# Scores of the first two steps among a batch's front products, first-group copies by pairs of heads, and two late projections moved to steps 2 and 4

### What does this kernel compute?

```python
# x: (8, 1024, 256)   adj: (1024, 1024)   B, N, D = 8, 1024, 256   H = 8   HD = 32
y = einsum('nm,bmd->bnd', adj, x)
x = layernorm(x + einsum('bnd,do->bno', y, weight) + bias)

q = (x @ Wq + bq).reshape(b, n, H, HD)
k = (x @ Wk + bk).reshape(b, n, H, HD)
v = (x @ Wv + bv).reshape(b, n, H, HD)
scores = einsum('bqhd,bkhd->bhqk', q, k) / sqrt(HD)
scores = scores + (1.0 - adj)[None, None, :, :] * -1e9
attn = softmax(scores, axis=-1)
out = einsum('bhqk,bkhd->bqhd', attn, v).reshape(b, n, d) @ Wo + bo
x = layernorm(x + out)
```

### What does the change do?

The queues copy pair by pair of heads: both halves of heads 0 and 1 first, and then both halves of heads 2 and 3. Score 0 stands behind the second value product, and score 1 behind unit 4; their masks and exps stand in the fronts of VectorE and ScalarE. The four value products share banks 2 and 3. Unit 6 moves from step 0 to step 2 and unit 7 from step 1 to step 4, on all three engines behind the mask or exp and the turn or copy of that step; units 6 and 7 exchange their banks (6 and 7).

```diff
--- before.py
+++ after.py
@@ -478,6 +478,7 @@
     ACT_ONLY = HG - 1
     RING_BANK, RING = 4, 3
     O_BANK = 7
+    AHEAD = 2
     with ExitStack() as ctx:
         q_parts = sb(ctx, "q_parts", [P, HEADS, N], F32R)
@@ -585,7 +586,9 @@
         qk_banks = [ring_bank("recip", SETS - 1), O_BANK, ring_bank("proj", NT - 2), ring_bank("proj", NT - 1),
-                    RING_BANK, RING_BANK + 1, O_BANK, RING_BANK + 2]
+                    RING_BANK, RING_BANK + 1, RING_BANK + 2, O_BANK]
+
+        v_banks = [2, 3, 2, 3]
         def taken_before(bank, f):
@@ -603,10 +606,7 @@
-        late = {0: (QF - 2,), 1: (QF - 1,)}
-        late_low = {0: (QF - 3,), 1: (QF - 2, QF - 1)}
-
-
+        late = {2: (QF - 2,), 4: (QF - 1,)}
         def wait_placed(engine, head, batches):
             if head < HG:
@@ -625,10 +625,12 @@
         def place_first(queue, placed, b, which):
-            for half in range(HALVES):
-                queue.wait_ge(qk_lo_ready, at(b, QF, 2 * half + which + 1))
-                for hh in range(HG):
-                    place_rows(queue, placed, 0, hh, which, slice(half * BANK, (half + 1) * BANK))
+            for pair in range(HG // 2):
+                for half in range(HALVES):
+                    if pair == 0:
+                        queue.wait_ge(qk_lo_ready, at(b, QF, 2 * half + which + 1))
+                    for hh in (2 * pair, 2 * pair + 1):
+                        place_rows(queue, placed, 0, hh, which, slice(half * BANK, (half + 1) * BANK))
         def at(b, per, n):
@@ -743,6 +745,13 @@
                                psum[:, qk_banks[f], :], ACT.Identity, bias=b_cols[:, which, g:g + 1]) \
                    .then_inc(qk_hi_ready, 1)
+            def exponentiate(b, i):
+                act.wait_ge(masked, at(b, STEPS, i + 1))
+                if i >= 2:
+                    act.wait_ge(turned, at(b, 2 * STEPS, 2 * (i - 1)))
+                act.activation(probs[:, i % 2], slot(i), ACT.Exp, bias=far[:, i:i + 1], scale=-1.0,
+                               accum_out=sums[:, i // HG, i % HG:i % HG + 1]).then_inc(probs_ready, 1)
+
             def front(b, after=None):
                 if after is None:
@@ -754,8 +763,10 @@
                     qk_high(b, f)
                 if after is not None:
                     roots(after)
-                for f in range(4, QF - 2):
-                    qk_high(b, f)
+                exponentiate(b, 0)
+                qk_high(b, 4)
+                qk_high(b, 5)
+                exponentiate(b, 1)
             def roots(b):
                 act.wait_ge(moments_ready, b + 1)
@@ -783,13 +794,6 @@
                     act.activation(probsT_of(s)[:, hh, TPH:NT, :].rearrange("p k q -> p (k q)"),
                                    psum[:, ring_bank("odd", i), :], ACT.Copy).then_inc(act_taken, 1)
-                def exponentiate(i):
-                    act.wait_ge(masked, at(b, STEPS, i + 1))
-                    if i >= 2:
-                        act.wait_ge(turned, at(b, 2 * STEPS, 2 * (i - 1)))
-                    act.activation(probs[:, i % 2], slot(i), ACT.Exp, bias=far[:, i:i + 1], scale=-1.0,
-                                   accum_out=sums[:, i // HG, i % HG:i % HG + 1]).then_inc(probs_ready, 1)
-
                 def take_recip(s):
                     act.wait_ge(recip_turned, at(b, SETS, s + 1))
                     if s >= 2:
@@ -800,12 +804,12 @@
                 for i in range(STEPS + T_LAG):
                     if i >= T_LAG:
                         take_even(i - T_LAG)
+                    if i >= T_LAG and (i - T_LAG) % HG == ACT_ONLY:
+                        take_odd(i - T_LAG)
+                    if AHEAD <= i < STEPS:
+                        exponentiate(b, i)
                     for f in late.get(i, ()):
                         qk_high(b, f)
-                    if i >= T_LAG and (i - T_LAG) % HG == ACT_ONLY:
-                        take_odd(i - T_LAG)
-                    if i < STEPS:
-                        exponentiate(i)
                     if i >= R_LAG and (i - R_LAG) % HG == 0:
                         take_recip((i - R_LAG) // HG)
                     if i >= STEPS and not last:
@@ -838,7 +842,7 @@
             def values(b, f):
                 dve.wait_ge(v_done, at(b, VF, f + 1))
-                dve.tensor_tensor(v[:, 2 * f:2 * f + 2, :], psum[:, f, :].rearrange("p (t d) -> p t d", t=2),
+                dve.tensor_tensor(v[:, 2 * f:2 * f + 2, :], psum[:, v_banks[f], :].rearrange("p (t d) -> p t d", t=2),
                                   b_rows[:, 0:1, :].broadcast_to([P, 2, D]), ALU.add).then_inc(v_ready, 1)
             def statistics(b, t):
@@ -860,14 +864,22 @@
                     ins = dve.bn_aggr(moments[:, t, :], stats[:, t, :])
                 ins.then_inc(moments_ready, 1)
+            def add_mask(b, i):
+                dve.wait_ge(mask_ready, MASK_PARTS)
+                dve.wait_ge(scores_done, at(b, STEPS, i + 1))
+                dve.sem_inc(passed, 1)
+                dve.tensor_tensor_reduce(slot(i), slot(i), mask[:, i // HG % NT, :], 1.0, FAR, ALU.add, ALU.min,
+                                         far[:, i:i + 1]).then_inc(masked, 1)
+
+            def first_steps(b):
+                add_mask(b, 0)
+                values(b, 2)
+                values(b, 3)
+                qk_low(b, 4)
+                add_mask(b, 1)
+                qk_low(b, 5)
+
             def attention(b, last):
-                def add_mask(i):
-                    dve.wait_ge(mask_ready, MASK_PARTS)
-                    dve.wait_ge(scores_done, at(b, STEPS, i + 1))
-                    dve.sem_inc(passed, 1)
-                    dve.tensor_tensor_reduce(slot(i), slot(i), mask[:, i // HG % NT, :], 1.0, FAR, ALU.add, ALU.min,
-                                             far[:, i:i + 1]).then_inc(masked, 1)
-
                 def take_odd(i):
                     s, hh = divmod(i, HG)
@@ -905,16 +917,16 @@
                 for i in range(STEPS + T_LAG):
                     if i >= O_LAG and (i - O_LAG) % HG == 0:
                         output((i - O_LAG) // HG)
-                    if i < STEPS:
-                        add_mask(i)
-                    for f in late_low.get(i, ()):
-                        qk_low(b, f)
+                    if AHEAD <= i < STEPS:
+                        add_mask(b, i)
                     if i > W_LAG + HG * (SETS - NT) and (i - W_LAG - 1) % HG == 0:
                         residual((i - W_LAG - 1) // HG - (SETS - NT))
                     if i % HG == 0 and i >= HG:
                         reciprocals(i // HG - 1)
                     if i >= T_LAG and (i - T_LAG) % HG != ACT_ONLY:
                         take_odd(i - T_LAG)
+                    for f in late.get(i, ()):
+                        qk_low(b, f)
                     if i >= S_LAG + HG * (SETS - NT) and (i - S_LAG) % HG == 0:
                         statistics(b, (i - S_LAG) // HG - (SETS - NT))
                 output(SETS - 2)
@@ -940,17 +952,15 @@
                     values(b + 1, 1)
                 scale_and_shift(b)
                 if not last:
-                    values(b + 1, 2)
-                    values(b + 1, 3)
-                    qk_low(b + 1, 4)
+                    first_steps(b + 1)
             for f in range(XF):
                 x1_low(0, f)
             for f in range(4):
                 qk_low(0, f)
-            for f in range(VF):
+            for f in range(2):
                 values(0, f)
-            qk_low(0, 4)
+            first_steps(0)
             for b in range(B - 1):
                 attention(b, False)
             attention(B - 1, True)
@@ -1006,35 +1016,42 @@
             def project_v(b, f):
                 pe.wait_ge(x1T_lo_ready, at(b, XF, DC * (f // 2 + 1)))
+                if f >= 2:
+                    pe.wait_ge(v_ready, at(b, VF, f - 1))
                 for t in range(2):
                     cols = slice((2 * f + t) * P, (2 * f + t + 1) * P)
-                    ins = rows_by_weight(f, slice(t * D, (t + 1) * D),
+                    ins = rows_by_weight(v_banks[f], slice(t * D, (t + 1) * D),
                                          lambda dc: (fT_hi[:, dc, cols], fT_lo[:, dc, cols]), WV)
                 ins.then_inc(v_done, 1)
+
+            def score(b, i):
+                s, hh = divmod(i, HG)
+                head, qt = HG * (s // NT) + hh, s % NT
+                if i % (HG * NT) < HG:
+                    wait_placed(pe, head, b + 1)
+                if i == 0:
+                    pe.wait_ge(x1T_lo_ready, at(b, XF, XF))
+                elif i == 1:
+                    pe.wait_ge(v_ready, at(b, VF, VF))
+                else:
+                    pe.wait_ge(probs_ready, at(b, STEPS, i - 1))
+                for half in range(HALVES):
+                    ins = pe.matmul(psum[:, 2 * (i % 2) + half, :], q_parts[0:PARTS * HD, head, qt * P:(qt + 1) * P],
```

(33 more changed lines are left out.)

### What does the profiler show before the change?

How to read it: one execution, slowest core, us unless ns; L and a number is a source line. 1 busy time by engine, 2 the same in 40 slices (tenths; PEclk the granted TensorE clock), 3 DMA queues, 4 the chain that set the end, 5 groups by cost and what they waited for, 6 DMA issues and landing times.

```text
span 1512.9 us, 40079 instructions
## 1 busy us (share of the span) xinstructions
PE 1453.9 (96%) x15936; PEld 1221.8 (81%) x15936; DVE 1160.8 (77%) x2420; ACT 1092.9 (72%) x2002; POOL 355.8 (24%) x549
## 2 busy tenths in 40 slices
PE   7999997999999999999999999999999999999996
PEld 6888886788878887888788878887888878887885
DVE  5544345788879887888698868886888688878886
ACT  4221211699779986998699859985998599868985
POOL 5232430221142114211421142114211421133111
PEclk9999999999999999999999999999999999999998
DMA  6112223700071007200630054003600360026000
GB/s 212 57 56 73 94 83 94 185 2 2 2 192 61 2 2 173 80 2 2 153 100 2 2 132 120 2 2 90 163 2 2 83 170 2 2 64 162 2 2 29
DMA packets 70818, 100.67 MB, mean 67 GB/s; under 512 B 10609, under 2 KB 53233, under 8 KB 70641
## 3 DMA queue, kind: packets, MB, share of 16 engines
q1 hardware_dynamic: 64496, 85.62, 20.9%
q0 software_dynamic: 6144, 12.60, 3.3%
HBM read 31.07 MB, written 16.78 MB: 32 GB/s over the span
## 4 chain that ended last, share of the span: by engine, by line
PE 69%; SPq 5%; ACT 3%; DVE 2%; DMA 2%; issue 1%; POOL 0%; DVEq 0%; POOLq 0%
PE psum L1059 27%; PE psum L1034 19%; PE psum L1080 17%; SPq L622 5%; PE psum L1003 2%; PE psum L994 2%; DMA q_parts<-probsT 2%; ACT probs L790 2%; PE psum L971 1%; PE psum L1066 1%; DVE psum L868 1%; DVE probsT L881 1%; DVE probsT L834 0%; ACT probsT L742 0%; ACT probsT L783 0%
## 5 line engine op out<-in xcount | busy, mean ns | idle before, releaser
L868 DVE CUSTOM_DVE_ANT_0 psum<-psum,mask 128x1024 f32<-128x1024 f32 x512 | 628.7, 1228 | 130.2 <-issue 112.9
L790 ACT ACTIVATE probs<-psum,far 128x1024 f32<-128x1024 f32 x512 | 572.6, 1118 | 61.8 <-DVE far L868 55.4
L1059 PE MATMUL psum<-ident,probs 128*128 128x128 f32 x4096 | 533.0, 272 | 0.5
L1059 PEld LDWEIGHTS psum<-ident,probs 128*128 128x128 f32 x4096 | 472.8, 140 | 68.7 <-issue 21.2
L1034 PE MATMUL psum<-k_parts,q_parts 96*128 96x512 f32 x1024 | 365.9, 438 | 21.9 <-DMA q_parts<-probsT 10.8
L776 ACT ACTIVATE probsT<-psum 128x512 f32<-128x512 f32 x512 | 304.8, 595 | 28.5 <-PE psum L1059 26.6
L1080 PE MATMUL psum<-probsT,v 128*32 128x128 f32 x8192 | 276.7, 276 | 3.1 <-ACT probsT L783 3.1
L881 DVE COPY probsT<-psum 128x512 f32<-128x512 f32 x384 | 260.0, 677 | 0.0
L1080 PEld LDWEIGHTS psum<-probsT,v 128*32 128x32 f32 x8192 | 208.2, 109 | 45.6 <-issue 44.3
L1034 PEld LDWEIGHTS psum<-k_parts,q_parts 96*128 96x128 f32 x1024 | 154.1, 189 | 83.7 <-issue 55.4
L697 POOL TENSOR_TENSOR recip_wide<-recip,ones 128x128 f32<-128x128 f32 x128 | 51.3, 401 | 638.1 <-DVE recip L886 638.1
(11 more groups left out here) (90 smaller groups left out, 1623.6 us busy)
## 6 DMA issues: line engine op xcount, KB each, us to landing
q_parts<-probsT SPq DMA_DIRECT2D x192, 64.0 KB, 2.9
k_parts<-probsT POOLq DMA_DIRECT2D x192, 64.0 KB, 2.7
q_parts<-q_staged SPq DMA_DIRECT2D x96, 128.0 KB, 2.9
k_parts<-x SPq DMA_DIRECT2D x96, 128.0 KB, 2.7
xin<-in_x SPq DMA_DIRECT2D x8, 1024.0 KB, 6.3
x_rows<-h SPq DMA_DIRECT2D x8, 1024.0 KB, 8.5
x<-x_rows SPq DMA_DIRECT2D x8, 1024.0 KB, 7.5
h<-x_rows SPq DMA_DIRECT2D x8, 1024.0 KB, 5.9
```

The source lines that it names most:

```text
L790: act.activation(probs[:, i % 2], slot(i), ACT.Exp, bias=far[:, i:i + 1], scale=-1.0, accum_out=sums[:, i // HG, i % HG:i % HG + 1]).then_ ...
L868: dve.tensor_tensor_reduce(slot(i), slot(i), mask[:, i // HG % NT, :], 1.0, FAR, ALU.add, ALU.min, far[:, i:i + 1]).then_inc(masked, 1)
L1059: ins = pe.transpose(psum[:, ring_bank(kind, i), t * P:(t + 1) * P], probs[:, i % 2, kt * P:(kt + 1) * P], ident[:])
```

### How long did it take before?

| what | value |
|---|---|
| time, median of 3 runs | 1515.66 us (1512.3 to 1519.46) |
| the profiled execution | 1514.68 us, its span 1512.9 us |
| granted TensorE clock, mean | 0.994 of full speed |
| TensorE busy | 1453.9 us (96%) |
| VectorE busy | 1160.8 us (77%) |
| ScalarE busy | 1092.9 us (72%) |
| one mask with row bound (L868) | 1228 ns, and 142 ns for the read of the accumulator |
| one exp (L790) | 1118 ns, and 199 ns for the read of the accumulator |
| one copy out of a turned half (L776 on ScalarE, L881 on VectorE) | 595 and 677 ns |
| one high part, one low part of a unit near 583 us (L742, L834) | 0.69 us, 0.75 us |
| all waits of the scores for a DMA of `q_parts`, listed | 10.8 us in 10 waits |

### What happened to the run time?

Change in run time: +3.0%.

| | before | after |
|---|---|---|
| time, median | 1515.47 us (1512.3 to 1519.46, 4 runs) | 1560.81 us (1557.67 to 1562.19, 4 runs) |
| ratio | | 1.0295, 95% interval 1.028 to 1.0311 |
| span of the profiled execution | 1512.9 us | 1555.9 us |
| TensorE busy | 1453.9 us | 1461.3 us |
| granted TensorE clock, mean | 0.994 | 0.985 |

The change makes the kernel 45.3 us slower, 5.7 us for each of the eight batches. From the page after: the span, the busy times, and two groups with their idle time (turns, scores).

What follows compares the result with a forecast made beforehand. TensorE, held up by the q and k copies, bounds each batch's front. Idle of 3.0 + 0.7 + 1.9 + 1.3 = 6.9 us against 3 to 4 before loses near 20 us over eight fronts: 1535 us, range 1515 to 1547.

Steps and rivals of the forecast that it cites:

- Score 0 would wait 3.0 us: At score 0's new place TensorE arrives at 578.0 but can start at about 581.1, so idles about 3.0 us.
- The waits behind score 2: Odd half of turn 0 waits about 0.7 us, turn 1 about 1.9 for bank 6, score 7 about 1.3 more.
- What was idle before: Per front before the change, 3 to 4 us of TensorE idle, set against 6.9 us after.
- some overlap: A loss of about 3 us in each of eight fronts, less what overlaps, was put near 20 us.
- it stopped at score 7: The last wait in the sum was score 7's, about 1.3 us, from masks 3 and 5 behind low parts.
- The strongest way to the other side: Copies land earlier, early exps spare later waits: about 1.5 us won per front, 1504 us; faster by over 0.5%: chance 0.12.

### Why the prediction missed: slower was right, the size was less than half

It foresaw 1535 us, from 1515 to 1547; the kernel took 1560.81 us, 45.3 us more than before where about 20 were forecast.

**The cause.** Two of the new places together make the loss: score 0 ahead of the last two value units, and projection units 6 and 7 in steps 2 and 4. With both put back, and all else as changed, the kernel took 1516.73 us, against 1560.81. They can't be priced one by one. With only the units back in steps 0 and 1 it took 1540.25 us: 20.6 us won, and score 0's early place then costs the other 23.5. With only score 0 behind the values it took 1566.3 us: nothing won. What binds them is head 2. Score 2 needs it, and its last copy landed 13.9 us after the first value product in the third batch of the changed kernel (12.8 before; medians of eight batches 14.0 and 13.2). Before, TensorE filled that stretch with the values, units 4 to 7 and scores 0 and 1, and started score 2 at 13.8. After the change units 6 and 7 (twelve products, 0.23 us apart, 2.8 us) stand behind score 2, so that idle time takes their place ahead of it, and the same products come on top behind it. With score 0 behind the values that idle time lay before score 2 instead (3.21 us). Behind score 2 the units also hold the ring's bank (turn 1 waits 1.37 us) and, by way of the sync queue and GpSimd's bias add, `recip_wide`.

**Score 0 would wait 3.0 us.** Head 0's last copy is the ninth instead of the fifteenth, but TensorE comes to score 0 before it has landed. It waited 3.34 us in the third batch, and 2.97 to 4.77 over the eight (mean 3.5). The mechanism held; the size was a little small. The forecast's own terms allow more: an issue that ends near 578.5 us and at most 3.2 us from there to score 0 give 581.7, where it went on with 581.1.

**The clock was left out.** In seven of the eight fronts the granted clock is 0.50 (1.2 GHz) from the start of score 0, or from just behind it in the first batch, after 2.97 to 4.77 us of idle time; in the second batch it stays at 1.00 after 3.19 us. In the third, score 0 and the next product are 0.99 us apart instead of 0.57, and nine products come 0.213 us apart instead of 0.113: 0.42 + 0.90 = 1.3 us. Over eight fronts the time to score 10 grew by 34.6 us and TensorE's idle time in it by 27.9; the 6.7 us between the two are products that ran longer. The Trainium skill, "TensorE: Matmul & The Clock Gate", Part 1, says that a gate passes only part of the clock pulses when the engine has been little busy; the trace agrees, with 0.50 after the wait and 1.00 ahead of it. With the wait filled by 24 needless products per front, the clock stayed at 1.00 in seven of the eight fronts, and in the third batch score 1 came 1.4 us earlier after score 0. The eight fronts became 7.1 us shorter in all, but the time did not change (1560.99 us), as scores 16 to 24 took 8.7 us more.

**The waits behind score 2.** Forecast were 0.7, 1.9 and 1.3 us; measured 0.66, 1.37 and 0.49. The waits named are in the trace (unit 5's low part; the ring bank of unit 6; for the last one an exp, of which it is only argued that masks behind low parts delay it), two sizes too large.

**What was idle before.** The forecast took 3 to 4 us per front off the loss. The waits that the trace shows in the third front before are 0.72 + 0.67 + 0.63 + 0.46 = 2.5 us. The sum for the third front is then 3.34 + 0.66 + 1.37 + 0.49 + 1.3 - 2.5 = 4.7 us; measured from the first value product to score 10 it is 33.6 - 29.4 = 4.2 us, and 4.3 in the mean of eight, where the forecast had about 3. Over eight fronts it had also taken off some overlap, to near 20 us; the runs show no such gain, as the fronts lost 34.6 us.

**The step that failed most: it stopped at score 7.** Nothing was put down for what the late units delay behind that. Another 8.5 us come between scores 16 and 24 over the eight batches (in the third they take 17.2 us instead of 15.7, in the first nothing is lost). Unit 7 in step 4 delays the second group's copies on the sync queue, behind them the load of h, behind it GpSimd's bias add and the next `recip_wide`, for which TensorE waited 7.9 us in seven batches instead of 0.8 in one. With the bias add eight steps later alone the changed kernel took 1548.26 us, 12.5 us less by the medians and 8.7 us less in the profiled executions, and these waits were gone. The whole is thus 34.6 us in the fronts and 8.5 behind them, 43.1 us, against the 43.0 by which the profiled span grew.

**The strongest way to the other side** was that copies land earlier and early exps win 1.5 us per front. They won nothing: even with both places put back, the copies by pairs and the two early masks and exps gave 1516.73 us, ratio 1.0012 (1.0002 to 1.0022). In the third batch score 0 then starts at 6.3 us instead of 9.1, since head 0 lands earlier, but score 2 at 14.1 instead of 13.8, since head 2 lands later.

**Why the copies can't hurry.** With heads 2 and 3 copied over both halves at once (18 instead of 24 copies, same bytes), on the kernel with score 0 behind the values, 12 us were won instead of the 30 expected: the DMA engines were busy at a share of 1.01 to 1.02 ahead of score 2. The Trainium skill, "Trainium Kernel Development and Optimization", Key Constraints, says that copies issued from several queues run on the same 16 DMA engines, and that more queues save only issue time; a share near 1.0 with two queues at work is in line with it. What share of the wall is issue and what is transfer was not separated further.

### What carries over to other kernels?

List, for every step that waits for a transfer, the time at which the transfer lands and the work that the engine has ahead of it. Moving work from ahead of the last such wall to behind it can cost that work's full length, and shortening an earlier wait then may give nothing: here 1566.3 us with score 0's wait nearly gone, against 1560.81. Bringing a consumer forward is worth something only if the last of its group comes forward too. And follow a moved producer along every in-order queue that stands behind it, past the stretch that you meant to change: here a projection moved from step 1 to step 4 held up a bias add near step 16. Last, check a sum over several batches by all of them: the third batch alone lost 1.5 us between scores 16 and 24, the mean of the eight is 1.1.

### What was not expected of the hardware?

Idle times of 2.97 us (fourth batch) and 3.34 us (third) were followed by a granted clock of 0.50, one of 3.19 us (second batch) was not; so the length of the wait alone did not decide it here. In the third batch the products that started from 588.3 to 591.2 us ran slow. And 48 copies of 64 KB within one core held the DMA engines at a busy share of 0.90 to 0.91 from 584 to 592 us (third batch of the changed kernel) while moving about 200 GB/s (196 and 217 in the two halves of that stretch).
